# An expert layer's second product in fp32, with tokens on the output partitions

### What does this kernel compute?

```python
x = x + cross_attention(layernorm(x), ctx)   # 16 heads of 64, 77 keys, D = 128
z = layernorm(x)                             # T x 128
logits = z @ W_router + b_router             # 8 experts, the best two kept
w = softmax(logits of the best two, else -inf)
for e in range(8):
    h = relu(z @ W1[e] + b1[e])              # T x 512
    y = h @ W2[e] + b2[e]                    # T x 128
    out = out + y * w[:, e][:, None]
return x + out
```

### What does the change do?

The second layer of all experts is computed in plain fp32 with the hidden features as the stationary operand and the weights moving, so tokens lie on the output partitions. The routing weight is then a scalar per partition, and one VectorE instruction per expert and tile of 128 tokens multiplies and adds into the sum. The biases enter as one small matmul (weights, 8 x 128, by `b2`) at the start of the sum. Gone are the splits of the hidden features and of second-layer weights, `turn_residual`, `spread` and its ScalarE copies, the weighting of expert 7's features and GpSimd's additions. `b2` becomes 128 columns of the constants in place of 8, and `pick` (8) is gone: 498 columns in place of 386. The output leaves in two DMAs of 64 KB.

```diff
-for _name, _width in (("ident", P), ("minus_half", NT), ("b1", NU), ("b2", NE), ("br", NE), ("wr", NE),
-                      ("bo", D), ("pick", NE), ("below", NE * NE)):
+for _name, _width in (("ident", P), ("minus_half", NT), ("b1", NU), ("br", NE), ("wr", NE),
+                      ("bo", D), ("b2", D), ("below", NE * NE)):
...
-HI_ACT = {"attention": (4,), "ffn": ((5, 4), (6, 8), (7, 8), (8, 15), (10, 20), (11, 22), (14, 25), (12, 26), (13, 29))}
-LO_POOL = {"attention": (4,), "ffn": ((6, 3), (8, 12), (10, 21), (14, 25))}
-LO_DVE = {"attention": (5,), "ffn": ((7, 15), (11, 24), (12, 24), (13, 28))}
+HI_ACT_EARLY = (2,)
+HI_ACT = ((3, 2), (4, 8), (5, 13), (6, 18), (7, 21))
+LO_POOL = (2, 4, 5, 6, 7)
+LO_DVE = (3,)
...
-RESIDUAL_AT, TURN_W_AT = 13, 19
-SPREAD_AT = (21, 24, 27, 30)
+TURN_W_AT, BIAS_AT = 21, 24
...
-            sp.wait_ge(acc_done, NE)
-            sp.dma_start(out, acc[:]).then_inc(out_done, 16)
-            sp.wait_ge(out_done, 16)
+            for t in range(NT):
+                sp.wait_ge(acc_tile[t], NE + 1)
+                sp.dma_start(out[:, t * D:(t + 1) * D], acc[:, t, :]).then_inc(out_done[t], 16)
+            for t in range(NT):
+                sp.wait_ge(out_done[t], 16)
...
             def down(j):
...
-                if is_split(j):
...
-                    product(o, high_piece(2 * e + 1)[:, cols], low_piece(2 * e + 1)[:, cols], h_hi[:, r, 0:n],
-                            h_lo[:, r, 0:n], k == 0, k == FB - 1).then_inc(down_done, 1)
-                    return
...
-                nc.tensor.matmul(o, w_raw[:, e, FF + k * P:FF + (k + 1) * P], h32[:, r, 0:n],
-                                 start=k == 0, stop=k == FB - 1).then_inc(down_done, 1)
+                bank, r = Y_BANKS[e % len(Y_BANKS)], j % RING
+                if k == 0 and e >= len(Y_BANKS):
+
+                    for t in range(NT):
+                        pe.wait_ge(acc_tile[t], e - len(Y_BANKS) + 2)
+                pe.wait_ge(relu_done, j + 1)
+                for t in range(c0 // P, c1 // P):
+
+                    mm = nc.tensor.matmul(ps[:, bank, t * P:(t + 1) * P], h32[:, r, t * P - c0:(t + 1) * P - c0],
+                                          w_raw[:, e, FF + k * P:FF + (k + 1) * P], start=k == 0 and t * P == c0,
+                                          stop=k == FB - 1, skip_group_check=True)
+                mm.then_inc(down_done, 1)
...
-            def spread(i):
+            def biases():
 
                 pe.wait_ge(wt_read, 1)
-                pe.wait_ge(sel_done, 1)
-
-                need(pe, wb_read, i)
-                for k in range(2):
-                    mm = nc.tensor.matmul(ps[:, SPREAD_BANK, k * TOK:(k + 1) * TOK],
-                                          sel_r[:, 2 * i + k, :], wt_r[:], start=True, stop=True)
-                mm.then_inc(wb_done, 1)
+                for t in range(NT):
+                    mm = nc.tensor.matmul(ps[:, BIAS_BANK, t * P:(t + 1) * P], wt[:, t * P:(t + 1) * P], b2_v[0:NE, :],
+                                          start=True, stop=True)
+                mm.then_inc(bias_done, 1)
...
                 elif n == 11:
-                    nc.vector.tensor_tensor(rw[:], chosen[:], of_tokens(den_inv[:]), ALU.mult)
-                    part = nc.vector.tensor_tensor(rw_r[:], chosen[:], of_tokens(den_inv[:]), ALU.mult)
-                elif n == 12:
-                    nc.vector.tensor_copy(w16[:, :, 0:NE], rw_r[:].bitcast(F32))
-                    part = nc.vector.tensor_tensor(w16[:, :, NE:2 * NE], rw[:], rw_r[:].bitcast(F32), ALU.subtract)
+                    part = nc.vector.tensor_tensor(rw[:], chosen[:], of_tokens(den_inv[:]), ALU.mult)
...
+            def start_sum():
+                dve.wait_ge(bias_done, 1)
+                dve.wait_ge(x2n_done, NT)
+                for t in range(NT):
+                    nc.vector.tensor_tensor(acc[:, t, :], ps[:, BIAS_BANK, t * P:(t + 1) * P], x2n[:, t, :],
+                                            ALU.add).then_inc(acc_tile[t], 1)
+
+            def weigh(e, t):
+                dve.wait_ge(down_done, last_job(e) + 1 if e >= EARLY else t * TILE_JOBS + (e + 1) * FB)
+                dve.wait_ge(top_step, TOP_PARTS)
+                dve.wait_ge(acc_tile[t], e + 1)
+                nc.vector.scalar_tensor_tensor(acc[:, t, :], ps[:, Y_BANKS[e % len(Y_BANKS)], t * P:(t + 1) * P],
+                                               rw[:, t, e:e + 1], acc[:, t, :], ALU.mult,
+                                               ALU.add).then_inc(acc_tile[t], 1)
```

More of the change, by code:

```diff
@@ L80 @@
 Y_BANKS = (2, 3, 4)
-LOGITS_BANK, TURN_BANK, SPREAD_BANK = 1, 1, 1
-TOP_PARTS = 13
+LOGITS_BANK, TURN_BANK, BIAS_BANK = 1, 1, 1
+TOP_PARTS = 12
 WARM = 6
@@ L90 @@
 NORM_DVE = tuple(u for u in range(2 * NT) if u not in NORM_POOL)
-SPLIT_DOWN = (2, 3, 5, 6)
-LAST = NE - 1
-PIECES = [2 * e + layer for e in range(EARLY, NE) for layer in range(2) if layer == 0 or e in SPLIT_DOWN]
-HI_ACT = {"attention": (4,), "ffn": ((5, 4), (6, 8), (7, 8), (8, 15), (10, 20), (11, 22), (14, 25), (12, 26), (13, 29))}
-LO_POOL = {"attention": (4,), "ffn": ((6, 3), (8, 12), (10, 21), (14, 25))}
-LO_DVE = {"attention": (5,), "ffn": ((7, 15), (11, 24), (12, 24), (13, 28))}
-REST_POOL = (2,)
+SPLIT = tuple(range(EARLY, NE))
+HI_ACT_EARLY = (2,)
+HI_ACT = ((3, 2), (4, 8), (5, 13), (6, 18), (7, 21))
+LO_POOL = (2, 4, 5, 6, 7)
+LO_DVE = (3,)
 TURN_X2_CHUNK = 5
 UP_CHUNKS = (8,)
-LOGITS_AT, TOP_AT, E_LG_AT = 9, 9, 13
-RESIDUAL_AT, TURN_W_AT = 13, 19
-SPREAD_AT = (21, 24, 27, 30)
[L115 to L122, removed]
+LOGITS_AT, E_LG_AT = 9, 13
+TURN_W_AT, BIAS_AT = 21, 24
 def count_of(n, order):
@@ L131, in expert_of @@
     return JOBS[j][0] // FB
[L134 to L139, removed]
 def last_job(e):
     return max(j for j in range(NJ) if expert_of(j) == e)
[L147 to L154, removed]
 def need(eng, sem, count):
@@ L177, in xattn_moe_kernel @@
         w_raw = sb("w_raw", [P, NE, 2 * FF])
-        w_hi, w_lo = sb("w_hi", [P, len(PIECES), FF], R32), sb("w_lo", [P, len(PIECES), FF], R32)
+        w_hi, w_lo = sb("w_hi", [P, len(SPLIT), FF], R32), sb("w_lo", [P, len(SPLIT), FF], R32)
         wa = sb("wa", [P, 4, H * DH])
         h32 = sb("h32", [P, RING, TOK])
-        h_hi, h_lo = sb("h_hi", [P, RING, TOK], R32), sb("h_lo", [P, RING, TOK], R32)
         con = sb("con", [P, CON_W])
-        sel_r = sb("sel_r", [2 * NE, NE, P], R32)
         ctx_sb = sb("ctx_sb", [P, P])
@@ L201, in xattn_moe_kernel @@
         x2_hi, x2_lo = sb("x2_hi", [P, TOK], R32), sb("x2_lo", [P, TOK], R32)
[L202 to L205, removed]
+        acc = sb("acc", [P, NT, D])
+        wt = sb("wt", [NE, TOK])
         least, ssum, rinv = sb("least", [P, NT, H]), sb("ssum", [P, NT, H]), sb("rinv", [P, NT, H])
@@ L218, in xattn_moe_kernel @@
         place = sb("place", [P, NT, NE])
-        rw, rw_r = sb("rw", [P, NT, NE]), sb("rw_r", [P, NT, NE], R32)
-        w16 = sb("w16", [P, NT, 2 * NE])
+        rw = sb("rw", [P, NT, NE])
         def constant(name):
@@ L226, in xattn_moe_kernel @@
         b1_v, b2_v, br_v, wr_v, bo_v = (constant(n) for n in ("b1", "b2", "br", "wr", "bo"))
-        pick = constant("pick")[0:2 * NE]
         ps = ctx.enter_context(nc.psum_tensor("ps", [P, 8, BANK], F32))
@@ L254, in xattn_moe_kernel, with raw_up, high_up, low_up @@
         pt_done, pt_read, pv_done, x2n_done = sem("pt_done"), sem("pt_read"), sem("pv_done"), sem("x2n_done")
-        x2r_done = sem("x2r_done")
         ln2_step, var2_done, rstd2_done, xn2_done = sem("ln2_step"), sem("var2_done"), sem("rstd2_done"), sem("xn2_done")
         x2t_done, x2_done = sem("x2t_done"), sem("x2_done")
-        x2_hi_done, x2_lo_done, acc_start = sem("x2_hi_done"), sem("x2_lo_done"), sem("acc_start")
-        sel_done = sem("sel_done")
+        x2_hi_done, x2_lo_done = sem("x2_hi_done"), sem("x2_lo_done")
         logits_done, top_step, e_lg_done = sem("logits_done"), sem("top_step"), sem("e_lg_done")
-        wt_done, wt_read, wb_done, wb_read = sem("wt_done"), sem("wt_read"), sem("wb_done"), sem("wb_read")
+        wt_done, wt_read, bias_done = sem("wt_done"), sem("wt_read"), sem("bias_done")
         w_hi_done, w_lo_pool, w_lo_dve = sem("w_hi_done"), sem("w_lo_pool"), sem("w_lo_dve")
[L265 to L278, removed]
+        up_done, relu_done, down_done = sem("up_done"), sem("relu_done"), sem("down_done")
+        acc_tile = [sem(f"acc_tile{t}") for t in range(NT)]
+        out_done = [sem(f"out_done{t}") for t in range(NT)]
+        def raw_up(e):
+            return w_raw[:, e, 0:FF]
+        def high_up(e):
+            return w_hi[:, SPLIT.index(e), :]
+        def low_up(e):
+            return w_lo[:, SPLIT.index(e), :]
         def pair_half(bank, half):
@@ L477, in turn_x2 @@
                 nc.tensor.transpose(ps[:, X2_BANK, t * P:(t + 1) * P], xn2[:, t, :], ident).then_inc(x2t_done, 1)
[L479 to L486, removed]
             def logits():
@@ L495, in logits, with split_weights @@
```

(166 more changed lines are left out.)

### What does the profiler show before the change?

One profiled execution on the slowest core, in us unless ns is written; L12 is line 12 of the kernel. 1 busy time (PEld: TensorE's weight loads), 2 busy tenths in 40 slices (PEclk: granted clock), 3 DMA queues, 4 the chain that ended last, 5 costly groups with the idle time before them and its releaser, 6 DMA issues.

```text
span 69.6 us, 1556 instructions; the slowest of 8 cores (66.2 to 69.6 us)
## 1 busy us (share of the span) xinstructions
PE 58.8 (85%) x394; PEld 54.2 (78%) x394; DVE 48.0 (69%) x107; ACT 38.7 (56%) x95; POOL 24.0 (34%) x30
## 2 busy tenths in 40 slices
PE   1950796599999997999999999499999999998830
PEld 1930794399999996999999999399899799897410
DVE  2500220993569999984235886999999999999960
ACT  0000056224238997926669989679899885564000
POOL 5300003900000066063009341619099363844400
PEclk9999999999999999999999999999999999999999
DMA  0497999999999830000000000000000000000002
GB/s 0 92 183 191 230 353 363 318 312 351 322 334 362 290 127 14 0 5 0 0 0 9 0 0 0 0 0 0 0 9 0 5 0 5 0 0 5 9 0 75
DMA packets 2889, 6.90 MB, mean 99 GB/s; under 512 B 448, under 2 KB 832, under 8 KB 2880
## 3 DMA queue, kind: packets, MB, share of 16 engines
q1 hardware_dynamic: 2448, 6.42, 28.7%
q10 hardware_dynamic: 432, 0.37, 2.8%
HBM read 6.66 MB, written 0.13 MB: 98 GB/s over the span
## 4 chain that ended last, share of the span: by engine, by line
PE 46%; DVE 23%; DMA 13%; issue 7%; ACT 3%; ACTq 1%; DVEq 1%; POOL 1%; POOLq 0%
DMA con<-in_consts 13%; PE ps L459 7%; PE ps L333 6%; PE ps L550 6%; PE ps L335 5%; PE ps L334 5%; PE ps L362 4%; PE ps L434 3%; DVE least L792 3%; PE ps L520 3%; DVE h L935 3%; ACT e_sb L641 3%; DVE h_hi L923 3%; PE ps L569 2%; DVE ssum L809 2%
## 5 line engine op out<-in xcount | busy, mean ns | idle before, releaser
L709 ACT ACTIVATE h<-ps,con 128x256 f32<-128x256 f32 (+1 forms) x40 | 16.3, 432 | 4.4 <-PE ps L335 3.0
L550 PE MATMUL ps<-h,w_raw 128*128 128x128 f32 (+1 forms) x48 | 10.4, 313 | 0.2 <-DVE h L935 0.2
L1012 POOL TENSOR_TENSOR e_sb<-e_sb,rinv 128x616 f32<-128x616 f32 x3 | 3.6, 1216 | 13.4 <-DVE rinv L816 13.4
L333 PE MATMUL ps<-x_hi,w_hi 128*128 128x256 f32 x24 | 8.2, 341 | 0.0
L1005 POOL TENSOR_TENSOR w_lo<-w_raw,w_hi 128x512 fp32r<-128x512 f32 x5 | 7.0, 1393 | 3.5 <-ACT w_hi L616 3.5
L550 PEld LDWEIGHTS ps<-h,w_raw 128*128 128x128 f32 x48 | 7.1, 190 | 1.0 <-issue 0.9
L923 DVE CAST h_hi<-h 128x256 fp32r<-128x256 f32 x16 | 7.6, 486 | 0.1
L990 POOL TENSOR_TENSOR rstd<-var,con 128x1 f32<-128x1 f32 (+1 forms) x3 | 1.8, 602 | 14.4 <-DMA con<-in_consts 9.1
L335 PE MATMUL ps<-x_hi,w_lo 128*128 128x256 f32 x24 | 6.7, 281 | 0.0
L334 PE MATMUL ps<-x_lo,w_hi 128*128 128x256 f32 x24 | 6.7, 280 | 0.0
L621 ACT ACT_TABLE_LOAD x1 | 1.3, 1283 | 9.5 <-PE ps L349 9.5
(11 more groups left out here) (105 smaller groups left out, 144.1 us busy)
## 6 DMA issues: line engine op xcount, KB each, us to landing
w_raw<-in_w_ffn SPq DMA_DIRECT2D x8, 512.0 KB, 13.8
wa<-in_w_attn SPq DMA_DIRECT2D x8, 256.0 KB, 9.6
con<-in_consts ACTq DMA_DIRECT2D x1, 193.0 KB, 9.3
xin<-in_x_nat ACTq DMA_DIRECT2D x1, 128.0 KB, 6.7
out_t<-acc SPq DMA_DIRECT2D x1, 128.0 KB, 1.7
ctx_sb<-in_ctx_t ACTq DMA_DIRECT2D x1, 38.5 KB, 6.0
```

The source lines that it names most:

```text
L333: nc.tensor.matmul(o, hi, rhs_hi, start=start, stop=False)
L550: nc.tensor.matmul(o, w_raw[:, e, FF + k * P:FF + (k + 1) * P], h32[:, r, 0:n], start=k == 0, stop=k == FB - 1).then_inc(down_done, 1)
L709: nc.scalar.activation(h32[:, j % RING, 0:c1 - c0], ps[:, UP_BANKS[j % len(UP_BANKS)], 0:c1 - c0], ACT.Relu, bias=b1_v[:, u:u + 1]).then_i ...
```

### How fast was the old version?

| what | before |
|---|---|
| time, median of 3 runs (lowest to highest) | 69.99 us (69.35 to 70.07) |
| span of the profiled execution, slowest core | 69.6 us (cores 66.2 to 69.6) |
| PE busy, matmuls | 58.8 us, 85% |
| VectorE busy | 48.0 us, 69% |
| ScalarE busy | 38.7 us, 56% |
| GpSimd busy | 24.0 us, 34% |
| granted TensorE clock, slowest core | 1.000 |

### What was expected?

TensorE was taken to set the pace in the stage of experts 2 to 7, VectorE close behind. 69.99 - 3.4 net gain + 0.8 for constants = 67.4, with 0.2 kept for unseen waits 67.6 us, range 66.3 to 69.4.

### What happened to the run time?

Run time went down by 3.0%.

| what | before | after |
|---|---|---|
| median of 4 runs (lowest to highest) | 69.80 us (69.35 to 70.07) | 67.60 us (67.34 to 67.69) |
| ratio after / before, 95% interval | | 0.970 (0.964 to 0.975) |
| span of the profiled execution, cores | 66.2 to 69.6 us | 63.8 to 66.2 us |
| VectorE busy, slowest core | 48.0 us, 69% | 29.8 us, 45% |
| GpSimd busy, slowest core | 24.0 us, 34% | 13.9 us, 21% |

A forecast was written before the change was run, and what follows sets the result against it.

The forecast's parts named there:

- 0.2 kept back: Whole kernel: 0.2 us added to the sum of 67.4 us for waits the prediction did not see.
- TensorE sets the pace and its work is the same before and after, so only the waits count: Stage of experts 2 to 7: TensorE's work priced at 20.7 us before and after, so the gain is the waits.
- the new wait: At expert 3's first `down`: about 0.5 us of waiting for the sum of expert 0, only just started after the biases.
- Nearly all 3.7 us of waits go, 0.5 comes back: Stage of experts 2 to 7: nearly all 3.7 us of TensorE's waits vanish, about 0.5 us returns at expert 3.
- The turn of the residual, before the stage, gives 0.2 us more: Before the stage of experts 2 to 7: dropping `turn_residual` gives 0.2 us more.
- The larger constants cost 0.8 us, all on the path: Before the first norm: constants growing from 193 to 249 KB land later, +0.8 us, all on the path.
- The tail stays within 0.1 us: End of the kernel: two VectorE instructions, then a DMA, claimed to stay within 0.1 us.
- The strongest case for slower: Constants land 2.7 us later and only 2 us of waits go, expert banks waiting for a late sum: 70.7 us.

### Why was the prediction right in the total and wrong in several terms?

The kernel takes 67.60 us; 67.6 was forecast. **The main cause of the gain is the stage of experts 2 to 7, which went from 24.44 to 21.97 us, -2.47: TensorE lost 2.6 us of waits for VectorE, its dearer fp32 products took back 1.1, and the new layout, with two small bias matmuls in place of four spreads of the weights, gave 0.97.** That the total met the forecast is luck, for its terms were off in both directions. Foretold were 3.2 us off the stage, 0.2 for the turn of the residual, 0.8 more for larger constants, nothing for the tail and 0.2 kept back; measured, as means over the cores, -2.47 for the stage, -0.99 for the head and +1.27 for the tail.

- **TensorE sets the pace and its work is the same before and after, so only the waits count.** Right in the main. With the second layer in fp32 alone, the layout left as it was, TensorE's work grew by 1.1 us and the stage shrank to 23.79 us: VectorE's splits of features and weights had cost 1.8 us of waits. Placing the turn of the routing weights two jobs later as well, where the changed kernel has it, gave 22.94 us: TensorE had waited 0.87 us for the weights. With that no wait was left in the old layout, and yet the changed kernel's stage is 0.97 us shorter. So part of what was counted as waits was work: a spread of weights over the partitions was priced at 0.43 us and costs 0.63 with the slower products around it, 2.5 for four, against 0.8 for the bias matmuls, 0.3 for the new wait and 0.4 for second-layer products in two parts. Of 2.47 us the layout gave 0.97, the dropped splits 0.65 net and a mere place in the order 0.85.
- **Nearly all 3.7 us of waits go, 0.5 comes back.** The direction was right, the size too large by 0.7 us: 20.7 + 0.5 was counted for the stage after, and 21.97 measured. The new wait was rightly placed, at expert 3's first second-layer product, and smaller, 0.26 us. A fifth early second-layer product, 0.22, was not counted, and the turn with the biases cost 1.05, not 0.66. The last six second-layer products took 2.84 us, 0.2 more than their price.
- **The turn of the residual, before the stage, gives 0.2 us more.** This step failed. Its TensorE work went, but from the tenth score product to the first split product, where it lay, the cores took 22.4 us before and 22.5 after.
- **The larger constants cost 0.8 us, all on the path.** This step failed. It divided the gap between two landings on one queue by the bytes, while a larger stream ran beside them from another queue (1.76 MB against 0.37 until they landed, on the slowest core before). 193 KB landed 8.0 us after issue (mean of eight cores), 249 KB after 7.9, and with `b2` taken out, 185 KB, after 7.8. Each set scatters by 1 to 2 us over the cores, and the size does not show in it. Nor were they on every core's path: on three of eight before, on one after.
- **Not in the sum: GpSimd's cast.** The change also drops a GpSimd cast that filled the selector for the spreads. The first norm's two VectorE instructions stood behind it: 1.55 us with it and 0.83 without, on every core; with the cast alone put back they took 1.55 us again and the kernel 68.80 us, 0.990 of the kernel before in place of 0.970. The Trainium skill, page "SBUF — State Buffer", section "Who interferes with whom", says that VectorE in a two-port mode and GpSimd take one pair of ports as an exclusive lock, so that the loser stands still for the whole instruction. The traces agree: VectorE's second instruction started 0.06 us behind the cast, took 1.05 us in place of 0.33 and ended 0.08 us behind it. That it ran in a two-port mode no run here shows.
- **The tail stays within 0.1 us.** This step failed. VectorE's part held (0.77 to 0.85 us), but the output in two DMAs of 64 KB made the rest 3.29 us in place of 2.10. With one DMA it was 2.25 us. The two tiles are done 0.3 us apart, so the first DMA gains little; it landed 1.5 to 1.6 us after its issue, where one of 128 KB took 1.7 to 2.0. The second is issued 0.4 us behind it and took 2.3 to 3.9 us. The Trainium skill, page "DMA: Bandwidth & Descriptors", section "Anatomy of one DMA — SWDGE (gpsimd) path", puts a fixed cost of about 2.0 us on each DMA issued from GpSimd, most of it the write's receipt. These go from SyncE's queue, and 1.7 us for 128 KB is less than that figure; that half the bytes save little, 0.1 to 0.2 us on the first of the two, the runs bear out. Both have rows of 512 B and only the second is slow, so the rows alone are not the cause; what holds the second is not shown. That one output DMA makes the whole kernel faster is not shown either: it took 67.13 us, and the unchanged kernel beside it 66.90 in the one execution that can be compared.

The strongest case for slower rested on the constants and on expert banks that wait in turn for a late sum; neither was there, for after 47.16 us in the profile every pair of products ran at 0.80 us.

### What carries over to other kernels?

Price TensorE's work on both sides of a change first: where it stays about the same, the waits are most of the gain, and each has its own cause, one of which here was only a place in the order of issue, worth 0.85 us without any new layout. Look also at what a removed instruction stood beside: a GpSimd cast that nobody waited for early on held VectorE for 0.7 us. And think twice before splitting a last store of 128 KB whose halves are ready 0.3 us apart: here the stretch behind the last instruction grew by 0.7 to 1.0 us. Last, a total that comes out right says little of its terms: compare stretch by stretch, on all cores.

### What did the hardware show that was not expected?

- A DMA's landing near the start did not follow its size: 185, 193 and 249 KB landed 7.8, 8.0 and 7.9 us after issue.
- Of two stores of 64 KB issued 0.44 us apart (profile of after), the first landed 1.5 to 1.6 us after its issue and the second 2.3 to 3.9 after its own; one of 128 KB took 1.7 to 2.0 us.
- Small products slow those around them. Two bias matmuls with 8 rows on the contracted side took 0.64 us, two full 128 x 128 ones 0.44; their four records start 0.21, 0.11 and 0.11 us apart, and the next product 0.20 behind the last, so the passes between keep the pace of a full one (0.11) and the time goes at the changes.
- The first split score products ran at half pace on some cores and not on others in one execution, and with them the head's scatter: 0.26 us each on core 7 of the kernel before until 17.07 us and then 0.14 for the same shape. The granted clock fell to 0.50 there at 13.7 us, after TensorE had stood idle for 1.86 us from 10.3 to 12.2, and was 1.00 again from 17.07 on: the two levels are 1.2 and 2.4 GHz. The two rates, from the timeline of that core, and its granted clock (the third figure from the end):

```profile
16.30 0.46 PE L333 MATMUL ps<-a_hi,x_hi 128*128 128x308 f32 x1
16.55 0.46 PE L334 MATMUL ps<-a_lo,x_hi 128*128 128x308 f32 x1
...
17.36 0.30 PE L335 MATMUL ps<-a_hi,x_lo 128*128 128x308 f32 x1
17.50 0.30 PE L333 MATMUL ps<-a_hi,x_hi 128*128 128x308 f32 x1
```

```profile
13.70:17.05 3.35, 3.35 (x15) 3.35 (x14) 1.95 (x5) 0.86 (x2) 0.00 (x0) 0.50 0.99 318
17.10:20.00 2.90, 2.90 (x26) 2.90 (x25) 2.44 (x4) 2.35 (x10) 0.00 (x0) 1.00 1.01 336
```

- A granted clock of 1.000 is not always a measured one. Core 2 of before, the slowest, has it on its page, but its products show the same change of pace at 20.0 us, where the trace's record of the clock begins; ahead of that the views print 1.00 with nothing recorded.
